# Heads of a graph attention layer: x turned inside the third pair of heads, and the keys' low part made by GpSimd

**Trace summary.** The page is one execution under the profiler, slowest core; times in us unless marked ns, Lnnn a source line. Parts: engine busy times, 40 slices in busy tenths (PEclk is TensorE's granted clock), DMA queues, the critical chain, the costliest instruction groups (busy, mean ns, idle before and its releaser), DMA issues. The chain is left out here.

```text
span 2731.3 us, 47016 instructions
## 1 busy us (share of the span) xinstructions
PE 2466.0 (90%) x14347; PEld 1500.3 (55%) x14347; DVE 2214.8 (81%) x3337; ACT 1897.3 (69%) x3505; POOL 492.5 (18%) x553
## 2 busy tenths in 40 slices
PE   4989955899899899999989989989998997999499
PEld 4879944455455455545545545545554553555277
DVE  5245555899899899999989989989998995999722
ACT  4446642688788688778868878868887885777443
POOL 1036611121112111121211112111211111000100
PEclk9989977899999999999999999999999998999799
DMA  4000000001010011010000101000000001000001
GB/s 111 0 16 0 0 0 31 16 20 20 16 23 20 16 20 20 20 20 19 20 17 20 23 16 20 19 17 24 19 20 16 21 19 43 1 0 0 0 0 31
DMA packets 63790, 50.14 MB, mean 18 GB/s; under 512 B 44376, under 2 KB 45920, under 8 KB 63456
## 3 DMA queue, kind: packets, MB, share of 16 engines
q1 hardware_dynamic: 63712, 48.98, 8.2%
HBM read 44.51 MB, written 4.46 MB: 18 GB/s over the span
## 5 line engine op out<-in xcount | busy, mean ns | idle before, releaser
L1014 ACT ACTIVATE scoreh<-scoreh,lowh 128x1024 f32<-128x1024 f32 x513 | 590.9, 1152 | 263.1 <-DVE lowh L1001 257.3
L991 DVE TENSOR_TENSOR scoreh<-s_psh,adjs 128x1024 f32<-128x1024 f32 x514 | 625.2, 1216 | 41.7 <-PE s_psh L961 35.9
L1001 DVE CUSTOM_DVE_ANT_0 scoreh<-scoreh,zeroh 128x1024 f32<-128x1024 f32 x513 | 654.9, 1277 | 0.0
L971 PE MATMUL turnedh<-ident,scoreh 128*128 128x128 f32 x4096 | 567.4, 282 | 0.0
L1024 ACT ACTIVATE prob_th<-turnedh 128x512 f32<-128x512 f32 x1024 | 550.9, 591 | 20.7 <-PE turnedh L971 19.4
L971 PEld LDWEIGHTS turnedh<-ident,scoreh 128*128 128x128 f32 x4096 | 445.2, 143 | 191.8 <-issue 144.5
L981 PE MATMUL o_psh<-prob_th,valuesh 128*64 128x512 f32 x2064 | 499.9, 605 | 0.0
L996 DVE TENSOR_SCALAR zeroh<-scoreh 128x1024 f32<-128x1024 f32 x514 | 365.1, 710 | 0.1
L1248 POOL TENSOR_TENSOR cat<-cat,positive 128x512 f32<-128x512 f32 x130 | 166.6, 1282 | 1017.4 <-ACT positive L1201 1017.4
L961 PEld LDWEIGHTS s_psh<-v_hh,xx_hh 64*128 64x128 f32 x1030 | 97.5, 186 | 302.0 <-issue 180.5
L961 PE MATMUL s_psh<-v_hh,xx_hh 64*128 64x512 f32 x1030 | 261.7, 504 | 1.5 <-DVE v_lh L1312 1.4
(11 more groups left out here) (212 smaller groups left out, 3833.8 us busy)
## 6 DMA issues: line engine op xcount, KB each, us to landing
rinv_rows<-rinv_line SPq DMA_DIRECT2D x129, 256.0 KB, 3.8
adjs<-in_adj SPq DMA_DIRECT2D x8, 512.0 KB, 6.6
rinv_line<-rinvh SPq DMA_DIRECT2D x129, 2.0 KB, 1.4
res<-in_x SPq DMA_DIRECT2D x8, 256.0 KB, 5.0
res_kept<-res SPq DMA_DIRECT2D x1, 2048.0 KB, 6.3
res_again<-res_kept SPq DMA_DIRECT2D x1, 2048.0 KB, 7.8
out<-res_again SPq DMA_DIRECT2D x8, 256.0 KB, 2.6
w_heads<-in_L_gnn_Wh SPq DMA_DIRECT2D x2, 256.0 KB
```

Of the source, the lines that this page charges most:

```text
L971: ins = nc.tensor.transpose(self.turned[k][:, m * P:(m + 1) * P], self.score[:, j % 4, c:c + P], ident[:])
L991: nc.vector.tensor_tensor(self.score[:, j % 4, :], self.s_ps[j % 2][:], adjs[:, j, :], ALU.mult)\
L1001: nc.vector.tensor_tensor_reduce(self.score[:, j % 4, :], self.score[:, j % 4, :], self.zero[:, j % 2, :], 1.0, 3.0e38, ALU.add, ALU.min, ...
L1014: nc.scalar.activation(self.score[:, j % 4, :], self.score[:, j % 4, :], ACT.Exp, scale=-1.0, bias=self.low[:, slot, j:j + 1], accum_out=s ...
```

**Timings so far.**

- median of 3 runs: 2732.85 us (2730.76 to 2736.01)
- profiled execution: 2733.14 us, span 2731.3 us
- mean granted TensorE clock: 0.951
- TensorE matmul busy: 2466.0 us, 90%
- VectorE busy: 2214.8 us, 81%
- ScalarE busy: 1897.3 us, 69%
- GpSimd busy: 492.5 us, 18%
- heads, from the first v to the last: 475.6 to 2258.4 us

**Computes.**

```python
def gat_layer(x, graph, W, b):
    h = x @ W
    s = jnp.einsum('bnd,bmd->bnm', h, h) * graph
    s = jnp.where(s == 0.0, NEG_INF, s)
    a = jax.nn.softmax(s, axis=2)
    return jnp.einsum('bnm,bmd->bnd', a, h) + b
heads = jax.vmap(lambda W, b: gat_layer(flow_x, graph, W, b))(Wh, bh)
...
x = jax.nn.leaky_relu(cat, negative_slope=0.01)
out = gat_layer(x, graph, W_out, b_out)
```

**Patch.** The turning of x for the next batch moves from the head of a batch to its third pair of heads (TURNING = 2): one half of the nodes in each of the pair's two passes, behind row tile 3. misc's order gets one more use in these passes, and `late` counts it. The third and the fourth pair stand unrolled behind a loop over the first two, on TensorE, ScalarE, VectorE and GpSimd. ScalarE makes a second, unrounded copy of v, v_full, and frees misc with it; GpSimd subtracts v_h from v_full to make v_l, and signals v_ok, for which TensorE waits in place of misc_used. VectorE's subtraction for v_l goes.

```diff
@@ heads
+                v_full = sb("v_full", [P, HN], ctx=ctx)
...
-                def base(b, i, s):
-                    return 3 + PER_BATCH * b + 2 + 2 * USES * i + USES * s
+                LOOPED, TURNING = H // 2 - 2, H // 2 - 2
+
+                def pairs(eng):
+                    with eng.Fori(0, LOOPED) as i:
+                        yield i, False
+                    yield TURNING, True
+                    yield H // 2 - 1, False
+
+                def base(b, i, s, turning):
+                    start = 3 + PER_BATCH * b
+                    if isinstance(i, int):
+                        return start + 2 * USES * i + ((USES + 1) * s if turning else 2 * (i > TURNING) + USES * s)
+                    return start + 2 * USES * i + USES * s
+
+                def late(use, turning):
+                    return use + 1 if turning and use > V else use
...
@@ TensorE, row tile j of a pass
                                     if j == 5:
-                                        pe.wait_ge(misc_used, at + V + 2)
+                                        pe.wait_ge(v_ok, p + 2)
                                     att.scores_by_rows(pe, 1 - s, xx_next, j - 5, g + 3)
...
                                 elif j == 2:
                                     make_v(pe, at + V, xx_next, p + 2)
+                                elif j == 3 and turning:
+                                    turn_x(pe, at + V + 1, s, b + 2)
...
-                            turn_x(pe, xx_use(b), b + 2)
-                            with pe.Fori(0, H // 2 - 1) as i:
-                                head_pair(b, c, i, False)
-                            head_pair(b, c, H // 2 - 1, True)
+                            for i, turning in pairs(pe):
+                                head_pair(b, c, i, turning, isinstance(i, int) and i == H // 2 - 1)
@@ ScalarE
-                def v_part(a, use, slot):
+                def v_part(a, use, slot, taken=None):
                     a.wait_ge(misc_ok, use + 1)
-                    nc.scalar.activation(att.v_h[:, slot], misc[:], ACT.Copy, scale=-1.0).then_inc(v_high, 1)
+                    nc.scalar.activation(att.v_h[:, slot], misc[:], ACT.Copy, scale=-1.0)
+                    if taken is not None:
+                        wait_apart(a, v_ok, taken)
+                    nc.scalar.activation(v_full[:], misc[:], ACT.Copy, scale=-1.0).then_inc(misc_used, 1)
...
-                        for k in range(2):
-                            wait_apart(a, misc_ok, xx_use(b) + k + 1)
-                            split_x(a, (b + 1) % 2, k)
-                        with a.Fori(0, H // 2) as i:
+                        for i, turning in pairs(a):
...
                                     if j == 3:
-                                        v_part(a, at + V, 1 - s)
+                                        v_part(a, at + V, 1 - s, p + 1)
+                                    if j == 4 and turning:
+                                        wait_apart(a, misc_ok, at + V + 2)
+                                        split_x(a, (b + 1) % 2, s)
@@ GpSimd
+                def low_v(pool, use, slot):
+                    wait_apart(pool, misc_used, use + 2)
+                    nc.gpsimd.tensor_tensor(att.v_l[:, slot], v_full[:], att.v_h[:, slot].bitcast(F32), ALU.subtract)\
+                        .then_inc(v_ok, 1)
...
-                        wait_apart(pool, misc_ok, xx_use(b) + 2)
-                        stage_x((b + 2) % B)
...
                                     if j == 7:
-                                        wait_apart(pool, misc_ok, at + V + 1)
+                                        low_v(pool, at + V, 1 - s)
                                         nc.gpsimd.tensor_copy(m_now[:], m_pair[:, (2 * i + s + 2) % H])\
                                             .then_inc(m_ok, 1)
+                                    if j == 8 and turning and s:
+                                        wait_apart(pool, misc_ok, at + V + 2)
+                                        stage_x((b + 2) % B)
@@ VectorE
-                        for k in range(2):
-                            v.wait_ge(xx_high, 2 * b + k + 3)
-                            low_x(v, (b + 1) % 2, k)
...
+                                    if j == 7 and turning:
+                                        v.wait_ge(xx_high, 2 * b + s + 3)
+                                        low_x(v, (b + 1) % 2, s)
                                     if j in (3, 7):
                                         normalise(v, p, j // 7)
-                                    if j == 6:
-                                        low_v(v, p + 2, 1 - s)
```

More of the change, by code:

```diff
@@ L1050, in heads @@
                 part = sb("part", [P, HN], ctx=ctx)
-                (batch_ok, values_ok, m_ok, w_ok, xx_high, v_high, cat_ok, proj_ok, zeroed) = sems(
-                    ctx, "batch_ok", "values_ok", "m_ok", "w_ok", "xx_high", "v_high", "cat_ok",
+                (batch_ok, values_ok, m_ok, w_ok, xx_high, v_ok, cat_ok, proj_ok, zeroed) = sems(
+                    ctx, "batch_ok", "values_ok", "m_ok", "w_ok", "xx_high", "v_ok_h", "cat_ok",
                     "proj_ok", "zeroed_h")
@@ L1065, in heads, with turn_x @@
                 PER_BATCH = 2 + USES * H
-                def base(b, i, s):
-                    return 3 + PER_BATCH * b + 2 + 2 * USES * i + USES * s
-                def xx_use(b):
-                    return 3 + PER_BATCH * b
+                LOOPED, TURNING = H // 2 - 2, H // 2 - 2
[11 more added lines that the diff above has]
+                    return use + 1 if turning and use > V else use
                 def halves(k):
                     return slice(k * HN, (k + 1) * HN)
-                def turn_x(pe, use, count):
+                def turn_x(pe, use, k, count):
                     pe.wait_ge(batch_ok, count)
-                    for k in range(2):
[L1081 to L1085, removed]
+                    pe.wait_ge(misc_used, use + 1)
+                    for m in range(4):
+                        ins = nc.tensor.transpose(misc[:, m * P:(m + 1) * P],
+                                                  batch_x[:, 4 * k + m].rearrange("p k c -> p (k c)"), ident[:])
+                    ins.then_inc(misc_ok, 1)
                 def make_v(pe, use, xx, count):
@@ L1092, in make_v, with head_out, project @@
                     nc.tensor.matmul(misc[:], m_now[:, 0], keys_l[:, xx], start=False, stop=True).then_inc(misc_ok, 1)
-                def head_out(pe, slot, p, at, half):
+                def head_out(pe, slot, p, use, half):
                     pe.wait_ge(w_ok, p + 1)
                     pe.wait_ge(att.av_used, 2 * p + half + 1)
-                    pe.wait_ge(misc_used, at + CAT[half] + 1)
+                    pe.wait_ge(misc_used, use + 1)
                     nc.tensor.matmul(misc[:], w_now[:, slot, 0:HID], o_norm[:, half], start=True, stop=True)\
                         .then_inc(misc_ok, 1)
-                def project(pe, p, at, w):
+                def project(pe, p, use, w):
                     pe.wait_ge(cat_ok, 2 * p + 2)
-                    pe.wait_ge(misc_used, at + PROJ + 1)
+                    pe.wait_ge(misc_used, use + 1)
                     for k in range(2):
@@ L1133, in _ @@
                 def _(pe):
-                    turn_x(pe, 0, 1)
+                    for k in range(2):
+                        turn_x(pe, k, k, 1)
                     make_v(pe, 2, 0, 1)
-                    pe.wait_ge(misc_used, 4)
+                    pe.wait_ge(v_ok, 1)
                     for j in range(3):
@@ L1139, in _, with head_pair @@
                     pe.wait_ge(att.start_ok, 5)
-                    def head_pair(b, c, i, last):
+                    def head_pair(b, c, i, turning, last):
                         for s in range(2):
                             p = H * b + 2 * i + s
-                            at = base(b, i, s)
+                            at = base(b, i, s, turning)
                             xx_next = 1 - c if s and last else c
@@ L1162, in head_pair @@
                                 if j in (0, 5):
-                                    head_out(pe, 1 - s, p, at, j // 5)
+                                    head_out(pe, 1 - s, p, at + late(CAT[j // 5], turning), j // 5)
                                 elif j == 2:
                                     make_v(pe, at + V, xx_next, p + 2)
+                                elif j == 3 and turning:
+                                    turn_x(pe, at + V + 1, s, b + 2)
                                 if j == 7:
-                                    project(pe, p, at, w_now[:, 1 - s, HID + 2:])
+                                    project(pe, p, at + late(PROJ, turning), w_now[:, 1 - s, HID + 2:])
                     with pe.Fori(0, B // 2) as pair:
@@ L1171, in _ @@
                             b = 2 * pair + c
-                            turn_x(pe, xx_use(b), b + 2)
```

(52 more changed lines are left out.)

**Outcome.** Faster: a run takes 1.7% less time than it did.

The changed kernel takes 2686.38 us (median, 2684.14 to 2688.21) against 2734.28 us for the kernel before in the same runs: a ratio of 0.9826, 95% interval 0.9809 to 0.9843, 48 us faster. It lies inside the predicted range, 29 us above the predicted 2657 us.

A forecast was written before the change was run, and what follows sets the result against it. TensorE was taken to bound the heads away from batch boundaries. 13 - 1.3 - 3, about 9 us for each of eight batches, gives 72 us, plus a few us from GpSimd's half: 2657 us, 8 times in 10 between 2632 and 2692.

The forecast's parts named there:

- TensorE bounds an ordinary pass: Away from batch boundaries TensorE is busy for all of a 200 us stretch, VectorE for 195.92; a pass takes 26.2 us.
- The boundary costs 13 us for each batch: At batch boundaries, where x is turned with nothing else to do: about 105 us in all, 13 us for each batch.
- What stays behind: After the move each batch keeps 1.3 us of transposes on TensorE and 3 us for waits and the loop's end.
- The low part on GpSimd: Takes 5.2 us in 200 off VectorE, which already has 4.1 us to spare; given a gain of only a few us.
- The other side: GpSimd's subtraction late or slowing VectorE: TensorE waits 1.5 us in 64 passes, 96 us, ending near 2755 us; slower: 0.05.

**Why the prediction was right in its direction and too high in its gain.**

The kernel became 48 us faster, 2686.38 us against 2734.28 us; 2657 us were forecast, about 76 us less than the kernel before. The main cause is that the boundary between batches no longer stands empty while x is turned: the seven changes of batch inside the stage took 277.6 us and now take 205.9 us. With the turning alone moved, and the keys' low part left to VectorE, the kernel took 2682.44 us, the whole gain. With the low part alone moved to GpSimd it took 2742.76 us, 9 us slower than before.

**TensorE bounds an ordinary pass: right.** It was forecast that a pass takes 26.2 us, set by TensorE, and that VectorE's subtraction (0.65 us a pass) is worth little. A pass took 26.3 us before, in the changed kernel, and in each of the four experiments. Taking 42 us of work (65 times 0.65) off an engine that was busy for 98% of the time bought nothing. That TensorE sets the length is read from its 26.29 us of busy time in a pass of 26.29 us. One run bears on it: with 0.60 us of transposes put into a pass, and no waits left for them, the pass became 0.4 and 0.7 us longer. No run took work off TensorE.

**The boundary costs 13 us for each batch: right.** The seven changes of batch inside the stage took 39.7 us on average, 13.4 us over an ordinary pass. TensorE was idle for 8.4 us of the 13.4 (8.2 were forecast), and its work took 5.0 us more, x's transposes included; its granted clock was 0.83 to 0.91 in these passes. In the changed kernel a change takes 29.4 us, 3.1 us over, and the clock is 1.00 in four of the seven and 0.89 to 0.94 in the other three.

**What stays behind was sized at 4.3 us for each batch, 1.3 of transposes and 3 for all waits and loop ends: this term failed.** It came to 7.1 us: 3.1 us at the boundary and 4.0 us in the third pair. Over the stage that is some 20 us of the 28 us by which the gain fell short; the start of the heads, told below, has most of the rest. Two things are in the 7.1 us.

- In the third pair the transposes take 1.2 us and the other 2.8 us are waits and their wake, 23 us over eight batches. ScalarE works in a fixed order and its copies of x stand ahead of an exponential; it stood idle 1.35 us for transposes that TensorE had queued behind 1.94 us of the mix. The exponential, the copy of the turned scores and TensorE's next transposes then all came late. With the same transposes issued ahead of the mix the kernel took 2664.44 us, and the pair cost 1.1 us over two ordinary passes. ScalarE's copies (1.2 us) and VectorE's subtractions (1.4 us) are still in those passes, and so cost next to nothing.
- At the boundary most of what is left goes with the engines' own loop ends. With ScalarE's, VectorE's and GpSimd's outer loops run over pairs of batches, the four changes of batch at which TensorE has no loop end of its own fell from 28.0 to 28.1 us to 26.3 us, and the kernel took 2680.05 us. At the other changes TensorE stands still 2.8 us with nothing to wait for that the profile shows, and its next work runs at a lower clock (0.65 granted on average; eight transposes in 1.97 us in place of 1.09 us). That part is read from the trace; no run took TensorE's loop end away. It is not new: the kernel before has the same three gaps, 7.9 us in all. New are those of ScalarE and VectorE, which the waits of the kernel before do not show. The Trainium skill, page "Runtime: NRT & Kernel Launch", section "Instruction fetch mechanics", says that a taken branch whose target is not among the code pages already loaded makes an engine stall for a fetch. The gaps at outer loop ends agree with that sentence: 1.7 us on VectorE (9.9 us in six), 2.3 us on ScalarE (14.0 us in six), 2.8 us on TensorE (8.4 us in three). The ends of the inner loops show no such gap: the passes around them are 26.3 us. The profile shows such loading beside the gaps: five packets of instructions come in within 6 us there. Instruction packets on q14 rose from 15 to 90 with the unrolled pairs (90 with the turning alone, 15 with GpSimd's part alone). That the loading is what the engines stand still for was not tried apart from the loops.

**The low part on GpSimd was given a gain of a few us: wrong by its sign.** Alone it costs 9 us, clear of the noise. Beside the turning it costs some 4 us (2686.38 against 2682.44 us), by medians whose intervals overlap; the profiled executions are 5.9 us apart. In a pass GpSimd's subtraction was never late: TensorE waited for it once, at the start, 2.6 us. Nearly all of the cost falls once, at the start of the heads: GpSimd makes the first low part before its opening fills, the fills come later, and one of VectorE's searches for zeros lasts 6.03 us beside them in place of 0.69 us. The stretch from the v made ahead of the loop to the first one in it takes 29.1 us with it and 21.1 us without it. So this stretch, which held the first of the eight turnings, gained 3.7 us in the changed kernel, where the forecast had 9 us for each batch; with the turning alone it gained 11.6 us. The Trainium skill, page "SBUF — State Buffer", section "SBUF: two separate sides", says that VectorE and GpSimd share one pair of ports, and that for some kinds of instructions one of them holds the pair to its end while the other engine is blocked. The long search beside the fills is in line with that, and goes further: the longest of the fills took 3.94 us, so VectorE's instruction of 6.03 us overlapped several. That the ports are why was not tried by itself; that it comes with GpSimd's later fills is what the four kernels with them (longest search 6.02 to 6.03 us) and the two without (1.93 and 1.77 us) show.

**The other side** (GpSimd's subtraction late or in VectorE's way in each of 64 passes, 96 us) did not come: ordinary passes stayed at 26.3 us.

**What to carry to other kernels.**

When a step that leaves the main engine idle is moved into a full stretch, price the waits at its new place as well as its work: here the work cost 1.2 us for each batch and the waits 2.8 us, and issuing the same work 1.9 us earlier took the waits away. Look at which engine's fixed order has the new wait in front of something that the bounding engine needs, and put the producer far enough ahead of it. Compare the length of a pass, not only busy shares: work taken off a nearly full engine gives nothing while another is fuller.

**What the runs showed of the hardware.**

- In the changed kernel, at the end of an outer loop, VectorE stood idle 1.7 us, ScalarE 2.3 us and TensorE 2.8 us on average, each with no wait that the profile shows. TensorE's gap was there before (2.6 us on average). In the 6 us around one such place the profile lists five DMA packets of instructions.
- One VectorE instruction on 128x1024 elements, 0.69 us as a rule, took 6.02 to 6.03 us beside a row of GpSimd fills, in all four kernels in which GpSimd's fills came later.
- GpSimd's copy of 128x256 elements into m_now takes 0.67 us in the kernel before and 1.40 us in the changed one, where it runs right behind the subtraction, beside VectorE; nothing waited for it.
- The waits listed for TensorE in a disturbed pass (0.50 and 0.42 us) were less than what the pass lost (28.43 us against 26.29 us, 1.5 us over the transposes): it was busy for 27.35 us of it, 0.5 us more than an ordinary pass and the transposes together. The length of the pass tells the cost; the waits on its list do not add up to it.
